# The skip term on TensorE and the gate on VectorE in a fused Mamba and FFN layer

## The chip, the cores and the metric

The kernel runs on one core of a Trainium2 chip. The metric is the device time of one execution in microseconds (us); the time of a kernel is the median of several runs.

## The reference

The input x has the shape 16 x 32 x 256 x 64. After a group normalisation it is read as 16 sequences of 2048 tokens with 256 channels. Each sequence goes through a Mamba block, a residual, a layer norm, an FFN with ReLU, a second residual and norm, a third norm, and two residuals with the input.

```python
def step(h, inp):
    d_t, B_t, C_t, u_t = inp
    dA = jnp.exp(d_t[..., None] * A)
    h = dA * h + (d_t * u_t)[..., None] * B_t[:, None, :]
    y = jnp.einsum('bdn,bn->bd', h, C_t)
    return (h, y)
_, ys = jax.lax.scan(step, h0, xs)
y = ys.transpose(1, 0, 2) + xi * Dp
y = y * jax.nn.silu(z)
return y @ out_proj_w.T
...
h = h + mamba(h, ...)
h = layer_norm(h, norm1_g, norm1_b)
y = jax.nn.relu(h @ ffn1_w.T + ffn1_b)
y = y @ ffn2_w.T + ffn2_b
h = layer_norm(h + y, norm2_g, norm2_b)
```

The change touches the two lines behind the scan: xi * Dp is added to the scan's result (the skip term; Dp is one number for each of 512 inner channels), and the sum is multiplied by silu(z) (the gate).

## The kernel before

The 16 sequences are cut into 64 chunks of 512 tokens, four to a sequence. For each chunk the state recursion is 64 scans on VectorE (DVE), one for each of 16 states and each of four blocks of 128 inner channels. Channels lie on the partitions and tokens along the free axis.

All engines run one written-out order, in periods of 64 steps. In the period of chunk c, four things are interleaved: the scans of chunk c ("scan"), the projections and convolution of chunk c+1 ("front"), what follows the scan of chunk c-1 ("back": skip term, gate, output projection, first norm, FFN), and the second and third norm, the residuals and the store of chunk c-2 ("end"). Each engine has a table of which step does which piece, so an instruction's place on its engine is fixed, and semaphores alone tie the engines together.

One step s of the scan part, with the lines of the profile:

- ScalarE (ACT) writes exp(delta * A) for step s+1 into one of two PSUM banks (L736, `decay`), as soon as the scan that read that bank is done.
- GpSimd (POOL) multiplies delta * u by B (L862, `times_b`), up to eight steps ahead of the scan.
- DVE scans (L1029, `scan`). The first chunk of a sequence starts from 0.0; the other three read a start value of each partition from `carry`.
- TensorE (PE) turns one 128-token tile of the state, so that tokens lie on the partitions (L507, `turn_h`, four transposes into one of two banks). Three of four tiles are multiplied by C and added into `y` by DVE (L1039 and L1042, `add_state`); PE turns a tile at step s, and DVE adds it at step s+1. The fourth tile is scaled by ACT (L745) and summed by PE (L515).

Of the back part the change touches this chain. At steps 10, 11, 13 and 14 PE turns the finished `y` back to channels on partitions, one block of 128 channels at a time, into a shared PSUM bank (L526, `turn_y`). At steps 12, 13, 15 and 16 DVE forms u * D + y from that bank into `u` (L1058, `skip`). At steps 21, 22, 24 and 25 POOL multiplies `u` by `sz`, which holds silu(z) (L886, `gate`). At steps 27 to 31 PE reads `u` for the output projection (L539). At steps 50 to 56 ACT writes the FFN's ReLU output `ff` (L775, `keep_ff`), and at steps 57 to 63 PE reads it (`ffn2`).

Of the end part it touches the residual input `xw`. SyncE (SP) loads it at step 1 of the period (`load_residual`); POOL scales it at steps 31 and 35 (L904) and adds it to the output at step 44 (L908).

At step 35 ACT takes the SiLU of the next chunk's u, with two loads of its function table, and at steps 51 and 57 softplus and the second SiLU likewise; `decay` waits behind them.

Of the kernel before, what the change touches and what calls it, by code (L numbers as in the profile page):

```python
# [22 lines left out]
ALU = mybir.AluOpType  # L23
ACT = mybir.ActivationFunctionType

P = 128
# [42 lines left out]
def layer_kernel(nc, x, consts, win_t, bin_c, convw, convb, wx, wc, wdt, alog, dpar, wout, n1g, n1b,  # L69
# [10 lines left out]
    with ExitStack() as ctx:  # L80
        def sb(name, shape, dt=F32):
            return ctx.enter_context(nc.sbuf_tensor(name, shape, dt))

        def sem(name):
            return ctx.enter_context(nc.semaphore(name))
# [17 lines left out]
        a_neg = sb("a_neg", [P, JB, NS])  # L103
        d_par = sb("d_par", [P, JB])
        w_out = sb("w_out", [P, JB, DM])
        n1_g = sb("n1_g", [P, FB])
# [40 lines left out]
        rrow = group_avg  # L147
        xw = sb("xw", [P, FB, T])
        o = xt[:, :, :].rearrange("p (f a) d -> p f (a d)", f=FB)
# [24 lines left out]
        scaled, y_summed, y_set = sem("scaled"), sem("y_summed"), sem("y_set")  # L174
        rdiag_set, rrow_set, skip_set, gated = sem("rdiag_set"), sem("rrow_set"), sem("skip_set"), sem("gated")
        ln_step, root_step, h1_set, ff_set, affine_step, o_set, resid_step = (
# [30 lines left out]
        def par(c):  # L207
            return c[1] % 2
# [52 lines left out]
        def _(sp):  # L261
# [38 lines left out]
            def load_residual(c):  # L300
                i, k = c
                wait(sp, resid_step, c, 3, 0)
                for f in range(FB):
                    sp.dma_start(xw[:, f, :].rearrange("p (v c) -> p v c", c=CH),
                                 x_nat[2 * i + k, f]).then_inc(xw_in, 16)
# [56 lines left out]
        def shared_bank(kind, k):  # L362
            return ps[:, FB0 + BANK_OF[(kind, k)], :]
# [3 lines left out]
        def _(pe):  # L367
# [50 lines left out]
            def back_read(k, c):  # L418

                if k < K_OUT:  # L420
                    wait(pe, skip_set, c, JB, k - K_YT + 1)
                elif k < K_N1T:
                    wait(pe, nrm_set, c, 3 * Q, 2 * (k - K_OUT + 1))
                elif k < K_FF1:
                    wait(pe, h1_set, c, FB, k - K_N1T + 1)
                elif k < K_FF2:
                    wait(pe, ff_set, c, MB, k - K_FF1 + 1)
                else:
                    wait(pe, nrm_set, c, 3 * Q, Q + 2 * (k - K_FF2 + 1))
# [88 lines left out]
            def back_bank(k):  # L518
                return shared_bank("back", k)

            def turn_y(c, j):
                wait(pe, summed, c, NS * QV, NS * QV)
                wait(pe, y_set, c, 1, 1)
                bank_free("back", K_YT + j, c)
                for q in range(Q):
                    mm = pe.transpose(back_bank(K_YT + j)[:, q * P:(q + 1) * P], y[:, par(c), q, j * P:(j + 1) * P],  # L526
                                      ident)
                mm.then_inc(back_mm, 1)

# [103 lines left out]
        def _(act):  # L633
# [13 lines left out]
            def back_bank(k):  # L647
                return shared_bank("back", k)
# [124 lines left out]
            def keep_ff(c, m):  # L773
                wait(act, back_mm, c, GB, K_FF1 + m + 1)
                act.activation(ff[:, m, :], back_bank(K_FF1 + m), ACT.Relu, bias=b_f1[:, m:m + 1]).then_inc(ff_set, 1)  # L775

# [62 lines left out]
        def _(pool):  # L839
# [42 lines left out]

            def gate(c, j):
                wait(pool, skip_set, c, JB, j + 1)
                wait(pool, silu_set, c, 2, 2)
                pool.tensor_tensor(u[:, par(c), j, :], u[:, par(c), j, :], sz[:, par(c), j, :],  # L886
                                   ALU.mult).then_inc(gated, 1)

            def affine2(c, k):
# [27 lines left out]
            def back_step(c, s):  # L917
                if s in (21, 22, 24, 25): gate(c, (21, 22, 24, 25).index(s))
                if s == 43: root(c, 0)
# [18 lines left out]
        def _(dve):  # L938
# [5 lines left out]
            dve.memset(mhalf[:, :], -0.5).then_inc(prep_dve, 1)  # L944
            dve.memset(xd[:, :], 1.0).then_inc(prep_dve, 1)
            dve.memset(carry[:, :, :], 0.0).then_inc(prep_dve, 1)
            dve.wait_ge(prep_act, 1)
# [102 lines left out]

            def skip(c, j):

                wait(dve, back_mm, c, GB, K_YT + j + 1)
                if j == 0:
                    wait(dve, front_mm, c, GF, G_C + 1)
                    wait(dve, du_set, c, JB, JB)
                w = u[:, par(c), j, :]
                dve.scalar_tensor_tensor(out=w, in0=w, scalar=d_par[:, j:j + 1],  # L1058
                                         in1=shared_bank("back", K_YT + j),
                                         op0=ALU.mult, op1=ALU.add).then_inc(skip_set, 1)  # L1060


# [32 lines left out]
            def back_step(c, s):  # L1095
                if ("back", s) in AGGR_AT: norm_aggr(c, AGGR_AT[("back", s)])
                if s in (12, 13): skip(c, s - 12)
                if s in (15, 16): skip(c, s - 13)
                if s in (30, 33): norm_stats(c, 0, (s - 30) // 3)
                if s == 62: norm_stats(c, 1, 0)  # L1100
# [73 lines left out]
```

## Time and profile before

| | |
|---|---|
| median of 3 runs | 9360.36 us (9350.65 to 9362.3) |
| profiled execution | 9356.22 us |
| its span, first to last instruction | 9354.4 us |
| mean granted TensorE clock | 0.917 |
| first scan, last scan's end | 192.51 us, 9263.9 us |

Busy time is that of an engine's own instructions. In the rows of groups, the two numbers behind the bar are the busy time of the group in us and the mean duration of one instruction in ns; behind the second bar stands the engine's idle time just before them, and what ended it. In a timeline the start, the duration and the engine come first, merged over the count behind the x; a bracket gives idle time before the instruction. Matrix products in fp32 stand as two instructions, transposes as one.

### The profile page before, as it was taken

The numbers are of one execution on the slowest core, as the hardware profiler recorded it, in microseconds if no ns is written. First come the engines' busy times: TensorE is split into PE (matmuls) and PEld (weight loads), VectorE is DVE, ScalarE is ACT, GpSimd is POOL, SyncE is SP. The second block draws the span as 40 slices with busy tenths as digits, with TensorE's granted clock in tenths as the row PEclk, the third lists the DMA queues.
The fourth block names the chain that finished last, engine by engine and source line by source line (L and its number), as shares of the span: only waits on it lengthen the run. The fifth ranks groups of instructions, "written<-read, shape, count | busy, mean of one in ns | idle before, by whom it ended". The sixth has DMA issues, their size and how long they took to land.

```text
span 9354.4 us, 111806 instructions
## 1 busy us (share of the span) xinstructions
PE 7461.8 (80%) x34344; PEld 4788.1 (51%) x34344; DVE 7982.4 (85%) x9948; ACT 5795.7 (62%) x8532; POOL 6933.6 (74%) x6468
## 2 busy tenths in 40 slices
PE   5778888788878888778888787887787887888886
PEld 4445555455545555455555555555455555555554
DVE  5888888888888888888888888888888889888886
ACT  2666666666666666666666666666666666666664
POOL 1677777777777777777777777777777777777776
PEclk8899989999999999999889999999999899999998
DMA  5111111111111111111111111111111111111111
GB/s 174 39 41 39 44 37 44 41 39 44 41 41 44 41 39 44 43 40 44 37 44 41 39 46 39 41 44 41 39 44 43 40 44 37 44 45 38 44 39 30
DMA packets 414744, 415.35 MB, mean 44 GB/s; under 512 B 280114, under 2 KB 347059, under 8 KB 414148
## 3 DMA queue, kind: packets, MB, share of 16 engines
q1 hardware_dynamic: 414148, 408.19, 14.2%
q8 instruction: 277, 4.54, 0.2%
q14 instruction: 319, 2.61, 0.1%
HBM read 372.48 MB, written 35.65 MB: 44 GB/s over the span
## 4 chain that ended last, share of the span: by engine, by line
PE 37%; DVE 24%; ACT 18%; issue 16%; POOL 4%; DMA 1%; DVEq 1%; SPq 0%; ACTq 0%; POOLq 0%
DVE h L1029 11%; PE ps L507 9%; DVE y L1042 8%; PE ps L539 5%; ACT ps L736 5%; PE ps L515 4%; PE ps L463 4%; PE ps L473 3%; POOL dbu L862 3%; PE ps L570 2%; PE ps L483 2%; ACT hs L745 2%; PE ps L491 2%; DVE st L1074 2%; ACT u L696 1%
## 5 line engine op out<-in xcount | busy, mean ns | idle before, releaser
L862 POOL TENSOR_TENSOR dbu<-du,bb 128x512 f32<-128x512 f32 x4096 | 5172.2, 1274 | 1516.7 <-DVE h L1029 1499.5
L736 ACT ACTIVATE ps<-delta,a_neg 128x512 f32<-128x512 f32 x4096 | 2814.4, 691 | 2589.9 <-DVE h L1029 2575.8
L1029 DVE TENSOR_TENSOR_SCAN h<-ps,carry,dbu 128x512 f32<-128x512 f32 x3072 | 3871.1, 1272 | 356.7 <-ACT ps L736 354.3
L507 PE MATMUL ps<-cst,h 128*128 128x128 f32 x16384 | 2726.1, 299 | 1774.1 <-ACT hs L745 1006.7
L507 PEld LDWEIGHTS ps<-cst,h 128*128 128x128 f32 x16384 | 2029.8, 153 | 3273.4 <-ACT hs L745 1265.8
L1042 DVE SCALAR_TENSOR_TENSOR y<-ps,cs,y 128x512 f32<-128x512 f32 x2880 | 2110.0, 733 | 691.3 <-PE ps L507 688.7
L1029 DVE TENSOR_TENSOR_SCAN h<-ps,dbu 128x512 f32<-128x512 f32 x1024 | 1228.0, 1211 | 154.5 <-ACT ps L736 120.9
L515 PE MATMUL ps<-hs,cst 128*128 128x512 f32 x2048 | 1137.7, 639 | 0.0
L463 PE MATMUL ps<-xn,w_in 128*128 128x512 f32 x2048 | 1074.3, 651 | 2.5 <-DVE v L1016 1.6
L745 ACT ACTIVATE hs<-ps,cs 128x512 f32<-128x512 f32 x1024 | 687.0, 671 | 9.9 <-PE ps L507 9.9
L870 POOL COPY carry<-h 128x4 f32<-128x4 f32 x768 | 145.7, 190 | 592.8 <-DVE h L1029 592.6
L463 PEld LDWEIGHTS ps<-xn,w_in 128*128 128x128 f32 x2048 | 378.6, 206 | 312.9 <-issue 277.2
L539 PE MATMUL ps<-w_out,u 128*128 128x256 f32 x2048 | 487.1, 381 | 7.1 <-POOL u L886 7.1
L558 PE MATMUL ps<-h,w_f 128*128 128x512 f32 x1024 | 489.3, 601 | 0.9 <-ACT h L770 0.9
L570 PE MATMUL ps<-w_f,ff 128*128 128x256 f32 x2048 | 484.2, 379 | 0.8 <-ACT ff L775 0.8
L849 POOL TENSOR_TENSOR du<-delta,u 128x512 f32<-128x512 f32 x256 | 317.4, 1273 | 196.7 <-ACT delta L728 185.7
L539 PEld LDWEIGHTS ps<-w_out,u 128*128 128x128 f32 x2048 | 381.0, 191 | 108.6 <-issue 60.8
L570 PEld LDWEIGHTS ps<-w_f,ff 128*128 128x128 f32 x2048 | 379.0, 190 | 101.5 <-issue 60.2
L1016 DVE SCALAR_TENSOR_TENSOR ps<-xi,w_cv,ps 128x512 f32<-128x512 f32 x512 | 381.8, 746 | 44.1 <-ACT ps L683 8.4
L491 PE MATMUL ps<-xd,w_dt 17*128 17x512 f32 x512 | 353.2, 775 | 0.7 <-ACT delta L723 0.7
L473 PE MATMUL ps<-u,w_x 128*112 128x512 f32 x512 | 348.9, 820 | 4.0 <-ACT u L696 4.0
L515 PEld LDWEIGHTS ps<-hs,cst 128*128 128x128 f32 x2048 | 341.9, 210 | 0.7 <-ACT hs L745 0.7
(102 smaller groups left out, 7674.3 us busy)
## 6 DMA issues: line engine op xcount, KB each, us to landing
bb<-b_rows SPq DMA_DIRECT2D x512, 512.0 KB, 3.6
xt<-in_x SPq DMA_DIRECT2D x64, 512.0 KB, 5.3
xw<-in_x SPq DMA_DIRECT2D x128, 256.0 KB, 5.2
out<-xt SPq DMA_DIRECT2D x128, 256.0 KB, 3.1
u<-in_x SPq DMA_DIRECT2D x8, 2048.0 KB, 8.2
sz<-in_x SPq DMA_DIRECT2D x8, 2048.0 KB, 11.0
b_rows<-xd SPq DMA_DIRECT2D x64, 32.0 KB, 3.8
w_in<-in_win_t SPq DMA_DIRECT2D x1, 1024.0 KB
```

The source lines that it names most:

```text
L463: mm = pe.matmul(bank("front", g), w_in[:, f, j * P:(j + 1) * P], xn[:, par(c), f, :], start=(f == 0), stop=(f == FB - 1))
L473: mm = pe.matmul(bank("front", G_XD)[0:96 + R, :], w_x[:, j, :], u[:, par(c), j, :], start=(j == 0), stop=(j == JB - 1))
L491: pe.matmul(bank("front", G_DT + j), w_dt[96:96 + R + 1, j * P:(j + 1) * P], xd[96:96 + R + 1, :], start=True, stop=True).then_inc(front_m ...
L507: mm = pe.transpose(turned_bank(n, q)[:, j * P:(j + 1) * P], state(c, n)[:, j, q * P:(q + 1) * P], ident)
L515: pe.matmul(ps[:, YS0, :], ident, hs[:, n % 2, :], start=(n == 0), stop=(n == NS - 1)).then_inc(y_summed, 1)
L539: pe.matmul(dst[:, r * DM:(r + 1) * DM], u[:, par(c), j, q * P:(q + 1) * P], w_out[:, j, :], start=(j == 0), stop=False)
L570: pe.matmul(dst[:, r * DM:(r + 1) * DM], ff[:, m, q * P:(q + 1) * P], w_f2[:, m, :], start=(m == 0), stop=False)
L736: act.activation(decay_bank(s), delta[:, par(c), j, :], ACT.Exp, scale=a_neg[:, j, n:n + 1]).then_inc(da_set, 1)
L745: act.activation(hs[:, n % 2, :], turned_bank(n, Q - 1), ACT.Identity, scale=cs[:, par(c), Q - 1, n:n + 1]).then_inc(scaled, 1)
L862: pool.tensor_tensor(dbu[:, n % 2, j, :], du[:, j, :], bb[:, g % 2, r, :], ALU.mult).then_inc(dbu_set, 1)
L1029: dve.tensor_tensor_scan(state(c, n)[:, j, :], decay_bank(s), dbu[:, n % 2, j, :], 0.0 if at_start(c) else carry[:, n, j:j + 1], ALU.mult, ...
L1042: dve.scalar_tensor_tensor(out=dst, in0=src, scalar=cn, in1=dst, op0=ALU.mult, op1=ALU.add).then_inc(summed, 1)
```

## The change

- `turn_y` keeps its four transposes, and PE then adds into the same bank a product of `d_diag` (a 128x128 diagonal matrix of D for the block, made once at the start) and `u` (128 x 512). The bank then holds y + D u.
- `skip` is gone. DVE's instruction in its place is the gate: it multiplies the bank by `sz` and writes `u`. POOL's gate is gone.
- `xw` becomes a view of the first half of `ff`. `load_residual` now also waits until the FFN of its chunk is read (`back_mm`), and `keep_ff` waits until the residual of the chunk before has been added (`resid_step`).

```diff
+        d_diag = sb("d_diag", [P, JB, P])
-        xw = sb("xw", [P, FB, T])
+        xw = ff[:, 0:FB, :]
@@ load_residual
                 wait(sp, resid_step, c, 3, 0)
+                wait(sp, back_mm, c, GB, GB)
@@ back_read
                 if k < K_OUT:
-                    wait(pe, skip_set, c, JB, k - K_YT + 1)
+                    wait(pe, gated, c, JB, k - K_YT + 1)
@@ turn_y
                 for q in range(Q):
-                    mm = pe.transpose(back_bank(K_YT + j)[:, q * P:(q + 1) * P], y[:, par(c), q, j * P:(j + 1) * P],
-                                      ident)
-                mm.then_inc(back_mm, 1)
+                    pe.matmul(back_bank(K_YT + j)[:, q * P:(q + 1) * P], y[:, par(c), q, j * P:(j + 1) * P], ident,
+                              is_transpose=True, start=(q == 0), stop=False, skip_group_check=True)
+                pe.matmul(back_bank(K_YT + j), d_diag[:, j, :], u[:, par(c), j, :], start=False, stop=True,
+                          skip_group_check=True).then_inc(back_mm, 1)
@@ keep_ff
                 wait(act, back_mm, c, GB, K_FF1 + m + 1)
+                wait(act, resid_step, after(c, -1), 3, 3)
@@ GpSimd
-            def gate(c, j):
-                wait(pool, skip_set, c, JB, j + 1)
-                wait(pool, silu_set, c, 2, 2)
-                pool.tensor_tensor(u[:, par(c), j, :], u[:, par(c), j, :], sz[:, par(c), j, :],
-                                   ALU.mult).then_inc(gated, 1)
-                if s in (21, 22, 24, 25): gate(c, (21, 22, 24, 25).index(s))
@@ VectorE
+            for j in range(JB):
+                dve.tensor_scalar(d_diag[:, j, :], ident, d_par[:, j:j + 1], None, ALU.mult)
-            def skip(c, j):
+            def gate(c, j):
                 wait(dve, back_mm, c, GB, K_YT + j + 1)
+                wait(dve, silu_set, c, 2, 2)
                 if j == 0:
-                    wait(dve, front_mm, c, GF, G_C + 1)
+                    wait(dve, front_mm, c, GF, GF)
                     wait(dve, du_set, c, JB, JB)
-                w = u[:, par(c), j, :]
-                dve.scalar_tensor_tensor(out=w, in0=w, scalar=d_par[:, j:j + 1],
-                                         in1=shared_bank("back", K_YT + j),
-                                         op0=ALU.mult, op1=ALU.add).then_inc(skip_set, 1)
+                dve.tensor_tensor(u[:, par(c), j, :], shared_bank("back", K_YT + j), sz[:, par(c), j, :],
+                                  ALU.mult).then_inc(gated, 1)
-                if s in (12, 13): skip(c, s - 12)
-                if s in (15, 16): skip(c, s - 13)
+                if s in (12, 13): gate(c, s - 12)
+                if s in (15, 16): gate(c, s - 13)
```

On PE, steps 8 to 15 of a chunk in mid-program stand so before (`cst` is the identity, `h` the state, `hs` the fourth tile, `w_in` the input projection's weight):

```order
L507 MATMUL ps<-cst,h 128x128 x12
L526 MATMUL ps<-cst,y 128x128 x4
L507 MATMUL ps<-cst,h 128x128 x4
L515 MATMUL ps<-hs,cst 128x512
L526 MATMUL ps<-cst,y 128x128 x4
L507 MATMUL ps<-cst,h 128x128 x4
L463 MATMUL ps<-xn,w_in 128x512 x2
```

The same place on PE in the changed kernel, whose lines are two higher:

```order
L528 MATMUL ps<-cst,y 128x128 x4
L530 MATMUL ps<-u,d_diag 128x512
L509 MATMUL ps<-cst,h 128x128 x4
L517 MATMUL ps<-hs,cst 128x512
L528 MATMUL ps<-cst,y 128x128 x4
L530 MATMUL ps<-u,d_diag 128x512
L509 MATMUL ps<-cst,h 128x128 x4
L465 MATMUL ps<-xn,w_in 128x512 x2
```

Each turned block of y has one product of 512 columns behind it, ahead of the next turning of the state. The third and the fourth block follow in the same way, each between two turnings of the state.

On DVE the same steps, 11 to 16, stand so before (the rows with `h` are the scans):

```order
L1042 SCALAR_TENSOR_TENSOR y<-ps,cs,y 128x512
L1029 SCALAR_TENSOR_TENSOR h<-ps,carry,dbu 128x512
L1058 SCALAR_TENSOR_TENSOR u<-u,d_par,ps 128x512
L1029 SCALAR_TENSOR_TENSOR h<-ps,carry,dbu 128x512
L1042 SCALAR_TENSOR_TENSOR y<-ps,cs,y 128x512
L1058 SCALAR_TENSOR_TENSOR u<-u,d_par,ps 128x512
```

In the changed kernel they stand so:

```order
L1041 SCALAR_TENSOR_TENSOR y<-ps,cs,y 128x512
L1028 SCALAR_TENSOR_TENSOR h<-ps,carry,dbu 128x512
L1057 TENSOR_TENSOR u<-ps,sz 128x512
L1028 SCALAR_TENSOR_TENSOR h<-ps,carry,dbu 128x512
L1041 SCALAR_TENSOR_TENSOR y<-ps,cs,y 128x512
L1057 TENSOR_TENSOR u<-ps,sz 128x512
```

Nothing on DVE has moved; one operation in four places is another one. The L1042 (now L1041) between the second scan and the second gate adds the tile that PE turns in the row L507 (now L509) ahead of the input projection.

## Rows read from the trace of the kernel before

**Rows 1.** The page's first part: busy time of each engine.

```profile
PE 7461.8 (80%) x34344; PEld 4788.1 (51%) x34344; DVE 7982.4 (85%) x9948; ACT 5795.7 (62%) x8532; POOL 6933.6 (74%) x6468
```

**Rows 2.** Groups of instructions by line, whole span.

```profile
L862 POOL TENSOR_TENSOR dbu<-du,bb 128x512 f32<-128x512 f32 x4096 | 5172.2, 1274 | 1516.7 <-DVE h L1029 1499.5 <-issue 0.2
L1029 DVE TENSOR_TENSOR_SCAN h<-ps,carry,dbu 128x512 f32<-128x512 f32 x3072 | 3871.1, 1272 | 356.7 <-ACT ps L736 354.3 <-issue 0.4
...
L1029 DVE TENSOR_TENSOR_SCAN h<-ps,dbu 128x512 f32<-128x512 f32 x1024 | 1228.0, 1211 | 154.5 <-ACT ps L736 120.9 <-POOL dbu L862 32.9
...
L539 PE MATMUL ps<-w_out,u 128*128 128x256 f32 x2048 | 487.1, 381 | 7.1 <-POOL u L886 7.1
...
L886 POOL TENSOR_TENSOR u<-u,sz 128x512 f32<-128x512 f32 x256 | 326.8, 1277 | 0.0
...
L526 PE MATMUL ps<-cst,y 128*128 128x128 f32 x1024 | 188.9, 317 | 3.1 <-ACT nrm L764 2.4
...
L1058 DVE SCALAR_TENSOR_TENSOR u<-u,d_par,ps 128x512 f32<-128x512 f32 x256 | 187.1, 731 | 4.5 <-PE ps L526 4.4
```

**Rows 3.** Timeline of PE, steps 11 and 12 of a chunk that begins at 1604.22.

```profile
1626.34 0.86 PE L507 MATMUL ps<-cst,h 128*128 128x128 f32 x4
1627.04 1.02 PE L515 MATMUL ps<-hs,cst 128*128 128x512 f32 x2
1627.90 0.60 PE L526 MATMUL ps<-cst,y 128*128 128x128 f32 x4
1628.34 0.60 PE L507 MATMUL ps<-cst,h 128*128 128x128 f32 x4
```

**Rows 4.** Timeline of DVE in the same chunk, step 13.

```profile
1630.40 0.73 DVE L1042 SCALAR_TENSOR_TENSOR y<-ps,cs,y 128x512 f32<-128x512 f32 x1
```

**Rows 5.** Timeline of PE, the same steps of a chunk that begins at 2177.89.

```profile
2200.39 1.06 PE L507 MATMUL ps<-cst,h 128*128 128x128 f32 x4
2201.24 1.92 PE L515 MATMUL ps<-hs,cst 128*128 128x512 f32 x2
2202.95 0.98 PE L526 MATMUL ps<-cst,y 128*128 128x128 f32 x4
2203.77 0.60 PE L507 MATMUL ps<-cst,h 128*128 128x128 f32 x4
```

**Rows 6.** Timeline of DVE in that chunk, step 13.

```profile
2204.45 0.72 DVE L1042 SCALAR_TENSOR_TENSOR y<-ps,cs,y 128x512 f32<-128x512 f32 x1
```

**Rows 7.** Stretches: length, busy us (instructions) by engine, PEclk, DMA share, GB/s.

```profile
2196.90:2203.70 6.80, 5.93 (x22) 4.79 (x23) 6.13 (x8) 4.58 (x9) 6.33 (x6) 0.50 0.20 74
...
1604.22:1747.54 143.32, 113.73 (x531) 72.18 (x530) 124.45 (x155) 90.66 (x136) 108.93 (x106) 0.94 0.13 41
2177.89:2321.27 143.38, 116.98 (x532) 75.21 (x531) 124.55 (x156) 90.83 (x136) 108.96 (x106) 0.90 0.13 41
1463.68:1604.22 140.54, 113.94 (x529) 72.95 (x528) 124.14 (x153) 90.09 (x134) 108.68 (x106) 0.93 0.14 42
2603.64:2747.67 144.03, 117.02 (x530) 74.23 (x529) 124.24 (x154) 90.20 (x134) 108.71 (x106) 0.91 0.14 41
```

**Rows 8.** Stretches of four chunks, first scan to first scan, and of fourteen times four.

```profile
3601.28:4167.55 566.27, 450.80 (x2116) 287.53 (x2115) 493.19 (x612) 361.70 (x535) 433.30 (x405) 0.94 0.14 42
1890.88:2464.64 573.76, 467.44 (x2116) 300.54 (x2115) 493.49 (x612) 362.30 (x535) 433.30 (x405) 0.90 0.14 41
744.00:8717.86 7973.86, 6445.97 (x29598) 4124.12 (x29597) 6906.53 (x8542) 5067.10 (x7464) 6066.47 (x5657) 0.92 0.14 42
```

**Rows 9.** Timeline of DVE, step 37 of the chunks that begin at 1463.68 and 2603.64.

```profile
1547.83 1.28 DVE L1029 TENSOR_TENSOR_SCAN h<-ps,carry,dbu 128x512 f32<-128x512 f32 x1 [2.12 <-ACT ps L736]
...
2688.06 1.28 DVE L1029 TENSOR_TENSOR_SCAN h<-ps,carry,dbu 128x512 f32<-128x512 f32 x1 [2.13 <-ACT ps L736]
```

**Rows 10.** Timeline of POOL and ACT in one period: last residual, first `ff`.

```profile
4821.33 2.35 POOL L908 TENSOR_TENSOR xt<-xt,xw 128x1024 f32<-128x1024 f32 x1
...
4851.27 0.69 ACT L775 ACTIVATE ff<-ps,b_f 128x512 f32<-128x512 f32 x1 [2.64 <-PE ps L558]
```

More of the change, by code:

```diff
@@ L174, in layer_kernel @@
         scaled, y_summed, y_set = sem("scaled"), sem("y_summed"), sem("y_set")
-        rdiag_set, rrow_set, skip_set, gated = sem("rdiag_set"), sem("rrow_set"), sem("skip_set"), sem("gated")
+        rdiag_set, rrow_set, gated = sem("rdiag_set"), sem("rrow_set"), sem("gated")
         ln_step, root_step, h1_set, ff_set, affine_step, o_set, resid_step = (
```

## The prediction

> **What bounds the kernel now.** The page's busy times come first [rows 1]: DVE has 85% of the span, PE 80%, POOL 74%, ACT 62%. No engine is full, so the reader has to look at who waits for whom, and that is in the groups [rows 2]. POOL's large group stands idle 1499.5 us for the scans, while the scans waited for POOL once, 32.9 us at the start. So POOL runs ahead and is no bound. The scans wait 354.3 + 120.9 us for ACT's decay. PE's own idle before the output projection is 7.1 us in one place, in the tail.
>
> Next are the stretches of whole chunks [rows 7, 8]. The chunks at 1604.22 and 2177.89 take 143.32 and 143.38 us, DVE busy for 124.5 of each, PE busy for 113.7 and 117.0, at a mean clock of 0.94 and 0.90. The same work takes 140.54 us in one chunk and 144.03 in another, and four chunks of a sequence 566.27 or 573.76. What differs is PEclk alone: it is at 1.0 or at 0.50, as in 2196.90 to 2203.70, that is at 2.4 or 1.2 GHz. Where the low stretches fall against the chunk's steps costs or saves up to 7.5 us for four chunks. The mean over fourteen sequences is 7973.86 / 14 = 569.56.
>
> **GpSimd loses the gate.** 256 instructions of 1277 ns [rows 2] are 327 us of POOL, 5.1 us per chunk. The cover is POOL's own idle time: scans do not wait for it. Worth 0, except in the tail. That DVE would run faster beside a POOL with less to do is shown by no row; 0 there too.
>
> **VectorE's operation.** `scalar_tensor_tensor` (731 ns) becomes `tensor_tensor`, 256 times. Both read the bank and one tensor of SBUF; the old one also read a value of each partition, `d_par`. No row has a `tensor_tensor` of this size on DVE. The nearest pair are the scans with and without such a value: 1272 against 1211 ns [rows 2]. So the price lies between 731 and 670; I take 670. The first gate's gain of a chunk is lost in the wait found below; the other three give 3 x 63 x 0.061 = 11.5 us, with 0 as the other bound.
>
> The row of the old operation has 731 ns. The Trainium skill ("VectorE: DVE Perf Modes", "The TRN2 errata") has measured 691 ns for an fp32 `tensor_tensor` of 512 elements; by that price the same three gates would give 7.6 us instead of 11.5, an estimate that moves the sum by 2. No run here shows it yet.
>
> **TensorE's product.** Four products of 128 x 512 per chunk. L515 is one such product: its successor starts 0.86 us later at the high clock (1627.04 to 1627.90, [rows 3]) and 1.71 later at the low one (2201.24 to 2202.95, [rows 5]). That adds 3.4 to 6.8 us of PE work per chunk, all of it in steps 10 to 14, where PE's order is fixed. Queued behind the first two products are the turnings of steps 11 and 12. Step 12's tile is what DVE adds at step 13. In the chunk at 1604.22:
>
> - The low clock ends within the L507 group of 1626.34: it takes 0.70 to the next start, between 0.85 (as in 2200.39 to 2201.24) and 0.44 (1627.90 to 1628.34), so the rise is at 1626.88.
> - The product starts at 1626.34 instead: 0.54 at low clock does 0.27 of its 0.86, the remaining 0.59 follow, end 1627.47.
> - Then the turning to 1627.91, L515 to 1628.77, the second block of y to 1629.21, its product to 1630.07, and the turning of step 12 to 1630.51. Its last row's end lies 0.16 behind (0.60 of duration for 0.44 of pace): 1630.67.
> - DVE took that tile at 1630.40 [rows 4]. With 0.04 for the semaphore it starts at 1630.71: **0.31 us late**. The first gate, a scan before it, has its product 1 us earlier and does not wait; the second, third and fourth have theirs before DVE comes to them.
>
> In the chunk at 2177.89 the clock rises at 2203.74 (L526 takes 0.82 where low pace is 0.85). The product runs whole at low clock to 2202.10, the turning to 2202.95, L515 (0.79 low, 0.46 high) to 2204.20, the second block to 2204.64, its product to 2205.50, the turning to 2205.94, end 2206.10, and DVE, which took it at 2204.45 [rows 6], comes **1.69 us late**.
>
> How many of each: a group of four rows of L526 lasts 0.60 at the high clock and 1.06 at the low one. 188.9 us in 256 groups [rows 2] make (188.9 - 256 x 0.60) / 0.46 = 77 groups at low clock. In the timeline they are the first block of y in 58 of 63 chunks and also the second in 19. So 19 x 1.69 + 39 x 0.31 = 44 us; with four scans shorter by 0.061 in the 14 or so first chunks of a sequence among the 39, 0.24 more each, **47 us**. Behind the late instruction stand the second gate and scan 14, and behind those ACT's decay and all else: DVE is full up to step 28, so the loss is carried on.
>
> **What is given back.** The chunk at 2177.89 has PE busy for 3.25 us more than that at 1604.22 and is 0.06 us longer: where a low stretch ends in steps 37 to 45, whatever reaches PE later does less of its work at the low clock. So a delay may be given back whole there, or not at all. I take half, the middle of these bounds: (47 - 11.5) / 2 = **+18 us**.
>
> **What is made worse.** The chunks at 1463.68 and 2603.64, both second in their sequences, reach step 37 at 84.15 and 84.42 us after their start [rows 9], 0.27 apart, and end 3.49 us apart [rows 7]. Six of the 15 second chunks are of the short kind, the first of them that in rows 7. A delay of 0.3 moves them to the long: **+20 us** (0 to 21).
>
> **The memory and the rest.** `keep_ff` must wait for the last residual: POOL began it at 4821.33 and ended 27.6 us before ACT wrote `ff` at 4851.27 [rows 10]; worth 0, and POOL comes there earlier without its gates. `load_residual` waits for the end of the FFN at step 63, some step later than now; its data is read at step 31. If that cover went, it would be POOL's 8 steps of lead. `d_diag` is made while the first sequences load. In the tail PE's wait of 7.1 us for POOL's gates [rows 2] goes, but PE does four products there: I take -2, with 0 and -7 as bounds.
>
> **Sum.** 18 + 20 - 2 = +36 on the profiled execution's 9356.22 us (span 9354.4): 9392. That execution lies 4 us below the median 9360.36, so against the median it is +32, or 0.34%. About 0.2% is what a measurement of this kernel can tell from no change.
>
> **Rivals.**
>
> 1. *All is given back.* For it: the pair 143.32 and 143.38. Against it: 140.54 and 144.03. Chunks keep their lengths, the tail gives 2: about 9355. Chance 0.25.
> 2. *Faster: the low clock moves out of the way.* The products fill some of PE's idle time at steps 14 to 17, and delays move every sequence into the 566.27 form. For it: the lengths change by steps at differences of a few tenths of a us. Against it: the delays go toward the longer form in the pair of rows 9. It decides if the first chunks keep out of the 573.76 form: 16 x (569.56 - 566.27) = 53, less 2: about 9301; with half the sequences 9328. Chance 0.20.
> 3. *Much slower: the long form everywhere.* 16 x (573.76 - 569.56) = 67 and the 1.69 of the low chunks not given back: 9423 to 9455. For it: 19 chunks already have the longer low stretch at step 10. Chance 0.10.
> 4. *The forecast*, 9372 to 9425. Chance 0.45.
>
> The range is 9325 to 9440: it leaves out half of rival 2 and most of rival 3, and holds the rest. The forecast's own range is 9372 to 9425. Faster by over 0.2% (under 9342): rival 2 and a little of rival 1, 0.23. Within 0.2%: most of rival 1 and the forecast's lower edge, 0.25. Slower (over 9379): 0.52.
>
> **What the profile will show.** PE busy up by some 200 us or more in a group of 512 instructions at the product's line; POOL down by 327; the gate's mean between 670 and 731 ns; a new wait of DVE for PE at the addition of step 13, 0.3 us in most chunks and 1.7 in some; no wait of ACT's `ff` for POOL. The prediction is wrong if that wait is missing, or if the second chunks of a sequence stay at 140.5 us, or if the share of low clock in steps 37 to 53 falls.

## The result, and the profile after

The changed kernel takes 9428.1 us (9424.4 to 9437.0, 4 runs) against 9359.39, a ratio of 1.0076 (95% interval 1.0059 to 1.0094): slower by 69 us. The forecast was 9392 with a range of 9325 to 9440. Direction and range hold, but the time lies outside the forecast's own 9372 to 9425; 36 us of the size are missing.

The page's first part, as [rows 1]:

```profile
PE 7604.2 (81%) x34856; PEld 4835.9 (51%) x34856; DVE 7971.4 (85%) x9952; ACT 5800.9 (62%) x8532; POOL 6628.1 (70%) x6212
```

The groups of the whole span that answer to [rows 2]:

```profile
L1041 DVE SCALAR_TENSOR_TENSOR y<-ps,cs,y 128x512 f32<-128x512 f32 x2880 | 2111.2, 733 | 782.5 <-PE ps L509 779.9
...
L542 PE MATMUL ps<-w_out,u 128*128 128x256 f32 x2048 | 484.2, 379 | 0.8 <-DVE u L1057 0.8
...
L530 PE MATMUL ps<-u,d_diag 128*128 128x512 f32 x512 | 283.7, 637 | 0.0
...
L779 ACT ACTIVATE ff<-ps,b_f 128x512 f32<-128x512 f32 x256 | 172.6, 674 | 12.7 <-PE ps L561 12.4
L1057 DVE TENSOR_TENSOR u<-ps,sz 128x512 f32<-128x512 f32 x256 | 172.5, 674 | 6.5 <-PE ps L530 6.5
```

The gate costs 674 ns where the skip cost 731. GpSimd's gates are gone (6933.6 us busy, now 6628.1), `ff` waits for TensorE alone, the output projection hardly waits. VectorE has less to do and is later: the additions at L1041 wait 780 us for turned tiles, where those of the kernel before waited 689:

```profile
L1042 DVE SCALAR_TENSOR_TENSOR y<-ps,cs,y 128x512 f32<-128x512 f32 x2880 | 2110.0, 733 | 691.3 <-PE ps L507 688.7
```

The timeline of TensorE in steps 11 and 12 of a chunk in mid-program, as [rows 3, 5], and of VectorE at its step 13, as [rows 4, 6]:

```profile
2205.21 1.29 PE L530 MATMUL ps<-u,d_diag 128*128 128x512 f32 x2
2206.33 0.60 PE L509 MATMUL ps<-cst,h 128*128 128x128 f32 x4
2206.77 1.02 PE L517 MATMUL ps<-hs,cst 128*128 128x512 f32 x2
2207.63 0.60 PE L528 MATMUL ps<-cst,y 128*128 128x128 f32 x4
2208.06 1.02 PE L530 MATMUL ps<-u,d_diag 128*128 128x512 f32 x2
2208.93 0.60 PE L509 MATMUL ps<-cst,h 128*128 128x128 f32 x4
```

```profile
2209.56 0.75 DVE L1041 SCALAR_TENSOR_TENSOR y<-ps,cs,y 128x512 f32<-128x512 f32 x1 [0.27 <-PE ps L509]
```

Product, turning, product, turning, and an addition that comes 0.27 us late: the walk of the prediction, which had 0.31. The next fence has stretches as [rows 7, 8]: a first and a second chunk of a sequence, four chunks, and fourteen times four.

```profile
2469.82:2613.12 143.30, 117.87 (x537) 75.41 (x536) 120.24 (x153) 90.76 (x135) 104.14 (x102) 0.93 0.13 41
2613.12:2756.54 143.42, 116.17 (x538) 73.28 (x537) 124.02 (x154) 90.30 (x134) 103.95 (x102) 0.94 0.13 41
3616.60:4190.04 573.44, 466.65 (x2147) 295.52 (x2146) 492.57 (x611) 362.21 (x534) 414.30 (x389) 0.94 0.13 41
746.11:8784.46 8038.35, 6553.97 (x30045) 4153.56 (x30044) 6896.35 (x8541) 5071.75 (x7464) 5799.20 (x5433) 0.93 0.13 41
```

Nearly every chunk now takes 143.3 to 143.4 us; the short ones of before are gone. By place in the sequence (means of fourteen) the first chunks went from 140.21 to 143.30, the second from 142.25 to 143.43, the third and fourth from 143.54 and 143.57 to 143.84 and 143.60. That is 43.3 + 16.5 + 4.6 us; with 2.1 ahead of the fourteen sequences and 1.6 behind them it makes the 68.2 us by which the span grew. The loss is in the first chunks above all: nine of the fourteen took 137.6 or 139.0 us before and five 143.2 to 143.7, and now all take 143.3.

The mean granted clock did not fall, it rose, from 0.917 to 0.927. Cutting the chunks of the fourteen sequences at the starts of their scans tells where the time went. Steps 13 to 16 take 20.7 us longer in all, the steps ahead of them and those from 17 to 36 take 22.2 less, and steps 37 to 53 take 66.1 more; the rest is unchanged. TensorE's time at the low clock (1.2 GHz) fell from 1263 to 1055 us, but inside steps 37 to 53 it rose, from 682 to 822. So the lateness of step 13 is back by step 37, and the loss is made behind it.

Here is the first chunk of the fifth sequence: stretches of the kernel before (its chunk begins at 2464.64), then of the changed kernel (2469.82).

```profile
2517.75:2521.16 3.41, 3.41 (x5) 1.24 (x6) 3.28 (x4) 2.28 (x4) 3.41 (x3) 0.50 0.42 154
2562.12:2565.53 3.41, 3.41 (x7) 1.64 (x8) 3.32 (x4) 2.38 (x4) 2.48 (x3) 0.50 0.00 0
```

```profile
2522.93:2526.34 3.41, 2.93 (x13) 1.45 (x12) 3.28 (x5) 2.28 (x5) 3.41 (x3) 1.00 0.41 154
2564.13:2577.78 13.65, 13.65 (x44) 8.81 (x43) 6.87 (x8) 5.54 (x10) 4.92 (x6) 0.50 0.02 7
```

And VectorE's timeline at its waits in the same two chunks, of before (steps 29, 42, 45) and of after (steps 13, 29, 42, 45):

```profile
2529.55 0.75 DVE L1042 SCALAR_TENSOR_TENSOR y<-ps,cs,y 128x512 f32<-128x512 f32 x1 [1.10 <-PE ps L507]
...
2560.67 0.75 DVE L1042 SCALAR_TENSOR_TENSOR y<-ps,cs,y 128x512 f32<-128x512 f32 x1 [2.08 <-PE ps L507]
...
2566.88 0.75 DVE L1042 SCALAR_TENSOR_TENSOR y<-ps,cs,y 128x512 f32<-128x512 f32 x1 [1.45 <-PE ps L507]
```

```profile
2496.09 0.75 DVE L1041 SCALAR_TENSOR_TENSOR y<-ps,cs,y 128x512 f32<-128x512 f32 x1 [0.65 <-PE ps L509]
...
2534.31 0.75 DVE L1041 SCALAR_TENSOR_TENSOR y<-ps,cs,y 128x512 f32<-128x512 f32 x1 [0.20 <-PE ps L509]
...
2567.03 0.75 DVE L1041 SCALAR_TENSOR_TENSOR y<-ps,cs,y 128x512 f32<-128x512 f32 x1 [3.39 <-PE ps L509]
...
2575.68 0.75 DVE L1041 SCALAR_TENSOR_TENSOR y<-ps,cs,y 128x512 f32<-128x512 f32 x1 [3.88 <-PE ps L509]
```

After, the chunk is 0.65 us late at step 13. The low stretch that lay at 53.1 us after the chunk's start is not there, so step 29 waits 0.9 us less, and the chunk comes to step 37 earlier than before, at 82.78 us instead of 83.21. Then it meets 13.65 us of low clock in steps 42 to 46, where TensorE is busy all the time, instead of 3.41, and waits 3.74 us longer in steps 42 and 45. A lateness of 0.65 us ends as 4.3 us.

The 13.65 us of low clock from step 42 or 43 are what the long first chunks have in common. The missing one at 53 us is not needed for it: four of the five long first chunks of the kernel before have both, and so have the ten (of fourteen) that take 143.3 to 143.4 us in e2 below, a kernel without products. What TensorE did as the clock fell differs. In the changed kernel the fall at 2564.13 comes inside the 32 products of 16 columns that make C, in the kernel before, at 2562.12, some 2 us behind their end (TensorE's rows, before and after):

```profile
2556.50 3.64 PE L483 MATMUL ps<-w_c,u 128*128 128x16 f32 x32
```

```profile
2561.56 4.50 PE L485 MATMUL ps<-w_c,u 128*128 128x16 f32 x32
```

### The profile page after: what moved, and what is told of

It reads as the page before. It is cut to its first block, busy times and chain, and to the rows that moved or that the text cites. A ratio compares the mean times of both kernels' runs of the same rounds, so it can differ in the third digit from the quotient of the medians.

```text
span 9422.6 us, 112893 instructions
## 1 busy us (share of the span) xinstructions
PE 7604.2 (81%) x34856; PEld 4835.9 (51%) x34856; DVE 7971.4 (85%) x9952; ACT 5800.9 (62%) x8532; POOL 6628.1 (70%) x6212
## 4 chain that ended last, share of the span: by engine, by line
PE 39%; DVE 25%; ACT 17%; issue 15%; POOL 1%; DMA 1%; DVEq 1%; SPq 0%; ACTq 0%; POOLq 0%
DVE h L1028 13%; PE ps L509 10%; DVE y L1041 7%; PE ps L542 5%; ACT ps L739 4%; PE ps L517 4%; PE ps L475 4%; PE ps L493 3%; PE ps L485 3%; PE ps L465 2%; PE ps L573 2%; ACT hs L748 2%; DVE st L1071 2%; ACT u L699 1%; ACT sz L705 1%
## 5 line engine op out<-in xcount | busy, mean ns | idle before, releaser
L509 PE MATMUL ps<-cst,h 128*128 128x128 f32 x16384 | 2689.0, 296 | 1705.8 <-ACT hs L748 945.0
L509 PEld LDWEIGHTS ps<-cst,h 128*128 128x128 f32 x16384 | 2013.1, 151 | 3327.6 <-ACT hs L748 1195.0
L1041 DVE SCALAR_TENSOR_TENSOR y<-ps,cs,y 128x512 f32<-128x512 f32 x2880 | 2111.2, 733 | 782.5 <-PE ps L509 779.9
L465 PE MATMUL ps<-xn,w_in 128*128 128x512 f32 x2048 | 994.5, 609 | 2.3 <-DVE v L1015 1.3
L465 PEld LDWEIGHTS ps<-xn,w_in 128*128 128x128 f32 x2048 | 353.0, 192 | 288.6 <-issue 252.1
L493 PE MATMUL ps<-xd,w_dt 17*128 17x512 f32 x512 | 381.0, 832 | 0.7 <-ACT delta L726 0.7
```

The source lines that it names most:

```text
L465: mm = pe.matmul(bank("front", g), w_in[:, f, j * P:(j + 1) * P], xn[:, par(c), f, :], start=(f == 0), stop=(f == FB - 1))
L493: pe.matmul(bank("front", G_DT + j), w_dt[96:96 + R + 1, j * P:(j + 1) * P], xd[96:96 + R + 1, :], start=True, stop=True).then_inc(front_m ...
L509: mm = pe.transpose(turned_bank(n, q)[:, j * P:(j + 1) * P], state(c, n)[:, j, q * P:(q + 1) * P], ident)
L1041: dve.scalar_tensor_tensor(out=dst, in0=src, scalar=cn, in1=dst, op0=ALU.mult, op1=ALU.add).then_inc(summed, 1)
```

## The experiments

Three theories stood. **Theory 1**: the first two products stand ahead of turned tiles that VectorE needs at once; this small lateness moves the later steps against the low stretches. **Theory 2**: the products cost by being there, since TensorE's added work moves the low stretches by itself. **Theory 3**: the gate on VectorE, its wait, or the FFN's memory is the cause. Each kernel was timed beside the kernel before (9348.60 to 9353.25 us).

### e1: the product alone

The product is added to the kernel before, with a matrix of zeros in place of `d_diag`.

```diff
+                pe.matmul(back_bank(K_YT + j), zero[:, :], u[:, par(c), j, :], start=False, stop=True,
+                          skip_group_check=True).then_inc(back_mm, 1)
```

> The kernel before, with one product more in each turning of y: a matrix of zeros times u is added into the bank (0 is added, the output is that of the kernel before); skip on VectorE, gate on GpSimd and the memory stay. Theory 1 (the product makes the step-13 add late, and the lateness moves the steps): about 9410 to 9440, and a mean wait of about 0.4 us at L1042 in step 13. Theory 2 (the product's work on TensorE changes where the low clock falls, and this lengthens the first and second chunks of the sequences): the same 9410 to 9440, with all chunks at 143.3 us. Theory 3 (the gate on VectorE, its wait for the last bank of the front group, or the FFN's memory is the cause): 9350 to 9370. The prediction's own sum, without the 11.5 us that the cheaper operation on VectorE gives: about 9400.

Measured: 9429.86 us, ratio 1.0080 (1.0063 to 1.0097). The product alone makes a loss as large as the whole change's; the skip, the gate and the memory of before are untouched in it. Theory 3 falls. Theories 1 and 2 gave the same figure here, so it does not part them.

### e2: everything but the product

```diff
-                pe.matmul(back_bank(K_YT + j), d_diag[:, j, :], u[:, par(c), j, :], ...)
```

> The kernel after, without the product of D and u (the term D u is left out of the result); the gate on VectorE and the memory stay as changed. Theories 1 and 2: no loss, 9340 to 9365, first chunks of the sequences at 137 to 140 us again. Theory 3: the loss stays, 9410 to 9430.

Measured: 9322.54 us, ratio 0.9966 (0.9953 to 0.9979). The rest of the change gains 30 us, more than was expected. The gate is 670 ns here, so 256 x 0.061 = 16 us are the operation's own; the remainder goes with third and fourth chunks of a shorter form (means 141.4 and 141.6 us), while first chunks get longer (141.7 for 140.2). The parts don't add up: 77 us lost in e1 less 30 gained here is not the change's 69.

### e4: the memory alone

```diff
-        xw = sb("xw", [P, FB, T])
+        xw = ff[:, 0:FB, :]
+                wait(sp, back_mm, c, GB, GB)
+                wait(act, resid_step, after(c, -1), 3, 3)
```

> The kernel before with the memory alone changed: the residual input in the FFN output's memory, its load behind the last bank of the back group, keep_ff behind the residual of the chunk before. Theories 1 and 2, and the prediction: 9345 to 9365, no new wait. Theory 3 (the memory): over 9380. If the memory gave the 30 us by which the change without the product was faster: 9322.

Measured: 9355.35 us, ratio 1.0004 (0.9994 to 1.0013). Worth nothing, as forecast.

### e3: the second product behind the turning of step 12

All products and all else of the changed kernel are kept; the second product of a chunk stands behind the tile that the step-13 addition needs, no longer ahead of it.

```diff
-                pe.matmul(back_bank(K_YT + j), d_diag[:, j, :], u[:, par(c), j, :], ...)
+                if j != 1: skip_term(c, j)
...
                 if s in (10, 11): turn_y(c, s - 10)
+                if s == 12: skip_term(c, 1)
```

> The kernel after, with the second of the four products of D and u moved behind the turning of step 12 in TensorE's order, so that the tile of the step-13 add is turned ahead of it. Theory 1: the wait of 0.43 us at step 13 goes and with it most of the loss, 9345 to 9375, first chunks at 137 to 140 us. Theory 2: the products are all still there, so 9410 to 9430, chunks at 143.3 us, although the wait at step 13 is gone.

Measured: 9261.2 us, ratio 0.9904 (0.9889 to 0.9918). One product that stands four transposes later is worth 167 us, and the kernel is faster than the one before, and by 61 us faster than e2, which has no products at all. So products on TensorE need not cost by being there, as theory 2 has it. The wait of step 13, 28.0 us over 63 chunks in the changed kernel, is 0. Theory 1 is right on the order, but the gain went 84 us past its best number: it is six times the wait. A third chunk of the fourth sequence, and the fourteen sequences:

```profile
2149.47:2289.47 140.00, 113.45 (x540) 72.22 (x538) 124.30 (x156) 90.50 (x136) 104.02 (x102) 0.96 0.14 42
...
739.83:8628.03 7888.20, 6418.76 (x30045) 4069.32 (x30044) 6898.47 (x8541) 5059.41 (x7464) 5792.33 (x5433) 0.95 0.14 42
```

### e9: that order, with the operations of before

The kernel of e1 with the second product placed as in e3.

> The kernel of e1 (the kernel before with a product of zeros in each turning; skip and gate on VectorE and GpSimd as before) with the second product behind the turning of step 12, as in e3. Theory 1 (the order in which the product stands ahead of the turning is what costs): the loss of e1 (9430) goes, 9270 to 9300, as e3 with the dearer operation on VectorE (64 x 4 x 0.057 = 15 us). If the gain of e3 came from the gate on VectorE and the freed GpSimd: 9340 to 9370. If the products on TensorE cost by themselves: over 9400.

Measured: 9373.07 us, ratio 1.0028 (1.0018 to 1.0037). The order wins 57 us of e1 back: the first chunks go from 143.4 to 139.4. But the third and fourth stay at 143.3 to 143.6, where e3 has 140.0 to 140.2. So theory 1's 9270 to 9300 was missed by 73 us, and the result stands next to the 9340 to 9370 that was set for a gain from VectorE's gate and the freed GpSimd. Most of what e3 has over e9 (112 us) is not the operation's 15 us; the table below has a candidate, a step 37 that comes 0.12 us earlier in e3. A kernel as e3 with the gate left on GpSimd was not tried.

### e5 and e6: a delay on VectorE alone

Nothing is added on TensorE; behind the scan of step 13 VectorE gets three copies (e5), or two multiplications (e6), of 40 columns.

```diff
                     if "scan" in parts: scan(c, s)
+                    if "scan" in parts and s == 13:
+                        for n in range(3): dve.tensor_copy(spare[:, n, :], ident[:, 0:40])
```

```diff
+                        for n in range(2): dve.tensor_tensor(spare[:, n, :], ident[:, 0:40], ident[:, 0:40], ALU.mult)
```

> The kernel before, with three small copies of 40 columns behind the scan of step 13 on VectorE (0.3 to 0.4 us in each chunk, into memory that nothing reads), nothing on TensorE. Theory 1: the delay alone brings the loss, 9400 to 9430, chunks at 143.3 us. Theory 2: the delay is given back at the waits of steps 37 to 45, 9355 to 9375, first chunks of the sequences at 137 to 140 us as before. Neither: 64 x 0.35 = 22 us kept whole, 9380.

> The kernel before, with two small multiplications of 40 columns behind the scan of step 13 on VectorE (about 0.18 us each by the rows of 16 columns, 0.36 us a chunk, into memory that nothing reads). It is the delay of e5 done with an operation that is not a copy. Theory 1 (what counts is how late VectorE is from step 13 on): first chunks at 143.3, 9400 to 9430, of which only 64 x 0.36 = 23 us are the instructions themselves. Theory 2: 9355 to 9380.

Measured: 9605.38 us (1.0275, 1.0260 to 1.0290) and 9529.95 us (1.0195, 1.0180 to 1.0211). Neither was the small delay that was meant: the operations took 1.38 and 1.44 us each, 253.5 and 179.1 us in all (the last section has the rows). So they don't test the small lateness, but they show a large one: 253 and 181 us longer for 253.5 and 179.1 us of work. Nothing of it was given back in the sum.

### e10 and e11: 0.4 us on VectorE alone

The delay is an operation that reads a bank, of the skip's form, ahead of the first gate in the kernel of e3 (e10) and ahead of the first skip in the kernel before (e11).

```diff
+                if j == 0:
+                    for n in range(2):
+                        dve.scalar_tensor_tensor(out=spare[:, n, :], in0=ident[:, 0:40], scalar=d_par[:, 0:1],
+                                                 in1=shared_bank("back", K_YT + j)[:, 0:40],
+                                                 op0=ALU.mult, op1=ALU.add)
```

> The kernel of e3 with two small operations of 40 columns on VectorE ahead of the first gate, which read the bank that this gate reads and write into memory that nothing reads: about 0.2 us each by the rows of 16 columns, 0.3 to 0.4 us a chunk, as late as the step-13 add was in the changed kernel; TensorE's program is that of e3. If the small lateness itself decides, by where step 37 then stands to the fall of the clock: chunks at 143.3, 9400 to 9440. If VectorE's lateness costs only what it takes: 9261 + 64 x 0.35 = 9283. If it is given back at the waits: 9255 to 9270.

> The kernel before with the same two small operations ahead of the first skip, nothing on TensorE. If a lateness of 0.3 to 0.4 us at step 13 alone does what the change did: first and second chunks of the sequences at 143.3, 9400 to 9440. If it costs only what it takes: 9350 + 22 = 9372. If it is given back at the waits of steps 37 to 45: 9345 to 9360.

Measured: e10 9365.19 us (1.0019, 1.0010 to 1.0029), e11 9396.26 us (1.0051, 1.0035 to 1.0068). The group of the delay in e10, and the same chunk of the sequence as above for e3:

```profile
L1064 DVE SCALAR_TENSOR_TENSOR spare<-cst,d_par,ps 128x40 f32<-128x40 f32 x128 | 25.4, 240 | 4.6 <-PE ps L534 4.6
```

```profile
2188.22:2331.60 143.38, 116.63 (x539) 73.54 (x538) 124.53 (x157) 90.69 (x136) 104.00 (x102) 0.94 0.13 41
```

25.4 us of operations cost e3 104 us, with TensorE's program unchanged. In e10 thirteen of fourteen first chunks keep 139.3, where the delay is swallowed by a wait at step 14; third and fourth chunks go from 140.0 to 143.4. Both results lie below the 9400 expected, since not all chunks are hit. In e11 the first chunks, which lose most in the change, rise only from 140.21 to 141.11 in the mean, not to 143.3: seven of the fourteen are long, and five of these have the form of the changed kernel, without the low stretch at 53 us and with 13.65 us of it from step 42 or 43. The timeline of VectorE at step 37 and the stretches behind it show how, for e3:

```profile
2233.05 1.28 DVE L1032 TENSOR_TENSOR_SCAN h<-ps,carry,dbu 128x512 f32<-128x512 f32 x1 [2.13 <-ACT ps L743]
```

```profile
2233.62:2237.03 3.41, 2.81 (x7) 1.73 (x8) 3.41 (x5) 3.00 (x6) 3.41 (x3) 0.50 0.01 2
2237.03:2240.45 3.42, 3.42 (x16) 1.84 (x15) 2.98 (x4) 1.79 (x4) 2.81 (x4) 1.00 0.62 151
```

and for e10:

```profile
2272.00 1.28 DVE L1033 TENSOR_TENSOR_SCAN h<-ps,carry,dbu 128x512 f32<-128x512 f32 x1 [2.13 <-ACT ps L744]
```

```profile
2272.38:2275.79 3.41, 2.62 (x7) 1.53 (x8) 3.41 (x5) 3.00 (x7) 3.41 (x3) 0.50 0.00 0
2275.79:2279.20 3.41, 3.41 (x9) 1.69 (x8) 1.77 (x2) 1.68 (x4) 2.98 (x4) 0.50 0.71 154
```

In e3 the scan of step 37 begins 0.57 us ahead of the fall of the clock, and the clock is back after 3.41 us. In e10 it begins 0.38 us ahead, and the clock stays low for 6.83. The next low stretch, from step 42 or 43, differs in the same way (e3, then e10):

```profile
2247.28:2250.69 3.41, 3.41 (x8) 1.69 (x8) 3.41 (x4) 2.24 (x4) 2.34 (x3) 0.50 0.00 0
```

```profile
2286.03:2292.86 6.83, 6.83 (x16) 3.20 (x15) 4.95 (x5) 3.27 (x6) 3.78 (x4) 0.50 0.00 1
```

Both together are 6.83 us more at half the clock, 3.4 us of TensorE's work, and the chunks differ by 3.38. The third chunks of the fourth sequence side by side (times in us):

| kernel | step 37 after the chunk's start | fall after step 37 | low for | chunk |
|---|---|---|---|---|
| e2 | 83.43 | 0.51 | 3.41 | 139.81 |
| e3 | 83.58 | 0.57 | 3.41 | 140.00 |
| e9 | 83.70 | 0.42 | 6.83 | 143.31 |
| before (third sequence) | 83.71 | 0.38 | 6.83 | 143.32 |
| e10 | 83.78 | 0.38 | 6.83 | 143.38 |
| after | 83.82 | 0.25 | 6.83 | 143.37 |

The row of the kernel before is from its third sequence. In its fourth the clock falls 0.22 us ahead of that scan, with the long stretch too.

The next count is over the second to fourth chunks of ten kernels (before, after, e1 to e4, e9 to e12; from the second sequence on, without the last two chunks), wherever the clock fell within 1 us of that scan's start. With the fall at less than 0.48 us behind the start, or ahead of it, there are 312 chunks with a mean of 143.5 us, 308 of them with the longer low stretch; at 0.48 to 0.65 us, 85 chunks with a mean of 140.1, all with the short one. The stretch from step 42 or 43 was the longer one, 6.83 us, in all the 308, and 3.41 us in the 89 with the short one. Fifteen at 0.77 to 0.80, all in e1, have the short one at step 37 but take 144.2. A tenth of a microsecond decides 3.4.

Coming early is no better. First chunks of the same kernels with the fall at 0.53 to 0.69 us (78) all take 138.8 to 139.4. At 0.80 to 1.04 all 18 take 143.3 to 143.9, at 1.05 to 1.10 eleven of 21 are short, at 1.13 to 1.35 three of 32. The kernel before has 0.62 in its first chunks of 139.0 us, the changed kernel 1.26 to 1.35.

The small products of C sort all kinds of chunk. In these kernels the clock falls 45 times more than 0.5 us ahead of their end, and stays low for 13.65 us each time; 311 times within 0.5 us of it, for 6.83 each time; 158 times 1.5 to 2 us behind it, for 3.41 each time; and 52 times 2 to 2.5 us behind, for 3.41 in 20 and 13.65 in 32. This is a count and no test: no run moved these products alone.

### e7 and e8: TensorE kept busy at step 36

Four products of 512 columns, overwritten later, fill the gap in which TensorE waits for ScalarE at step 37: in the kernel before (e7) and in that of e3 (e8).

```diff
+                for _ in range(4):
+                    pe.matmul(bank("front", G_XD)[0:96 + R, :], w_x[:, 0, :], xn[:, par(c), 0, :], start=True, stop=True)
...
+                if s == 36: keep_busy(c)
```

> The kernel before, with four products of 512 columns more on TensorE at the end of step 36, in the gap of 3.7 us in which it waits for ScalarE; they go into the x_proj bank and are overwritten there. VectorE's and ScalarE's programs are those of the kernel before. If the length of a chunk is set by where the low clock falls around steps 37 to 46, most chunks drop from 143.3 to about 139 us: 9120 to 9250. If TensorE's clock there does not matter: 9350 to 9365. If the products come at the low clock, 4 x 1.71 us, they push the tiles of step 37 back: 9400 to 9550.

> The kernel of e3 (the changed kernel with the second product behind the turning of step 12) with the four products more at the end of step 36 of e7. If the low clock around step 37 is what is left to win, all chunks at 139 us or less: 9050 to 9200. If not: 9255 to 9270. If the products come at the low clock and push back step 37: over 9300.

Measured: e7 9315.51 us (0.9965, 0.9952 to 0.9978), e8 9328.21 us (0.9977, 0.9965 to 0.9989). Better than before, far short of the hope, and e8 worse than e3. In the third chunk of e7 that begins at 1583.95, step 37 and what follows:

```profile
1667.64:1671.05 3.41, 3.13 (x12) 1.25 (x11) 3.40 (x4) 3.00 (x6) 3.41 (x3) 1.00 0.00 0
1678.20:1691.85 13.65, 13.65 (x43) 8.47 (x42) 8.42 (x9) 6.73 (x11) 5.76 (x6) 0.50 0.11 36
```

The clock stays high through step 37, and 10.6 us behind that step's start it falls for 13.65 us, while TensorE works without a gap. The fall comes inside the small products of C. The low stretch was moved, not removed. Why e8 is worse than e3 was not looked into.

### e12: the second product one more step later

```diff
-                if s == 12: skip_term(c, 1)
+                if s == 13: skip_term(c, 1)
...
-                if s in (12, 13): gate(c, s - 12)
+                if s in (12, 14): gate(c, s // 2 - 6)
```

> The kernel of e3 with the second product one step later on TensorE (in step 13, ahead of the third block of y) and the second gate one step later on VectorE (step 14 instead of 13), so that the input projection of step 12 and the tile of the step-14 add no longer stand behind that product. In e3 the second chunk of each sequence reaches step 37 0.40 us ahead of the fall of the clock, where the other chunks come 0.5 to 0.7 us ahead of it, and takes 144.0 instead of 139.2 to 140.0. If that margin decides: the waits of step 14 (0.16 us a chunk) go, second chunks 140.6, 16 x 3.4 = 54 us less, about 9205. If the margins come out otherwise by as little, a low stretch is added in other chunks: 9300 or more. If neither: 9250 to 9262.

Measured: 9261.23 us, ratio 0.9902 (0.9885 to 0.9918), as e3. The waits of step 14 did not go (0.10 us before the addition and 0.05 before the moved gate, in the mean, for 0.16), step 37 came only 0.02 to 0.05 us earlier, and the second chunks stay at 144.0. So it tests the rearrangement, not the margin in second chunks.

## Why the prediction was right, and what it missed

- **GpSimd's gate, worth 0, and the memory, worth 0**: neither makes the loss (e1), and the memory alone changes nothing (e4). That a GpSimd with less to do gives nothing was not tried by itself.
- **The operation, 670 ns taken**: 674 measured, 670 in e2. The Trainium skill's 691 ("VectorE: DVE Perf Modes", "The TRN2 errata") is too high for this form, which reads one input from a bank; the bound from the scans was the better one.
- **The products' lateness at step 13**: the walk was right, the count was not. 0.31 and 1.69 us were forecast, with 0.55 (0.31 + 0.24) in first chunks. Measured are 0.24 to 0.33 in 42 chunks, 0.63 to 0.70 in 15, 1.67 to 1.75 in 4 and none in 2, in all 28.0 us instead of 47: 1.69 was put on 19 chunks, and came in 4.
- **Half given back, +18**: this step failed. Giving back is no share. By step 37 the whole 20.7 us of steps 13 to 16 is back, as in rival 1; what follows depends on how step 37 and the steps behind it lie to the falls of the clock. The common third and fourth chunks are 0.02 to 0.03 us longer; their 4.6 us lie mostly in three chunks of 146.5, each with a wait of 1.67, against two of 146.0 to 146.1 before. e5 and e6, with far larger delays, gave back nothing.
- **Second chunks become long, +20**: 16.5 in the fourteen sequences, right in mechanism and nearly in size.
- **First chunks: no term at all, measured +43.3.** This is what is missing. The pair in [rows 9] was read for second chunks only. First chunks flip the other way round: they arrive at step 37 earlier, farther ahead of the fall, and have 13.65 us of low clock in steps 42 to 46, as five of them had before.
- **The tail, -2**: +1.6 behind the fourteen sequences, which one execution of each kernel can't tell from no change.

That the time fell into the range is in part luck: the term that is missing is larger than the whole sum of 36. The time came into rival 3's span (9423 to 9455, chance 0.10), and by its mechanism in part: four chunks take 573.44 us, as the long form's 573.76 [rows 8]. But the mean clock in them is 0.94, not 0.90, so it is not that form; other places are low. The prediction's three signs of error did not appear: the wait is there, the second chunks left 140.5 us, and the share of low clock in steps 37 to 53 rose, from 32% to 38% over the fourteen sequences (from 6.83 us to 17.06 in the first chunk shown).

That the place of one product turns the change from a gain into a loss is shown (e3 against the changed kernel); with the operations of before it accounts for 57 us of e1's 77 (e9). That 0.4 us on VectorE alone can cost four times itself is shown too (e10, in third and fourth chunks). For the first chunks, where most of the loss is, it is argued: with lateness alone (e11, 0.4 us where the change has 0.65) they have under a third of it, so the products' own place in TensorE's order may do the rest. What makes the clock fall where it does, and why the cuts lie near 0.48 and 0.7 us, stays open.

## What to carry to other kernels

When work is added to an engine off the bound, look at what stands right behind it in that engine's order and who waits for it: here the same products, with one of them behind the urgent tile, turned a loss of 0.8% into a gain of 1.0%. Where a period repeats and TensorE's clock changes within it, price a small lateness, or a small gain, by where it puts the later bursts against the low stretches, for every kind of period apart, not by its own length or by a share. And a mean clock that rises says nothing of the time: the changed kernel has less low clock in all than the kernel before, but more of it in steps 37 to 53, and is slower.

## What the runs showed of the hardware

The delays of e5 and e6 showed a wait that no semaphore names. The timeline of VectorE and GpSimd in e6, at step 13 of the third chunk of the fourth sequence:

```profile
2233.47 2.36 POOL L895 TENSOR_TENSOR nrm<-nrm,n_b 128x1024 f32<-128x1024 f32 x1
2234.37 2.73 DVE L1121 TENSOR_TENSOR spare<-cst 128x40 f32<-128x40 f32 x2
...
2235.78 2.49 POOL L863 TENSOR_TENSOR dbu<-du,bb 128x512 f32<-128x512 f32 x2
2237.02 0.74 DVE L1043 SCALAR_TENSOR_TENSOR y<-ps,cs,y 128x512 f32<-128x512 f32 x1
```

Two multiplications of 40 columns stand as busy for 2.73 us. Apart, the first runs from 2234.37 to 2235.88 and the second to 2237.10; GpSimd's instructions end at 2235.82 and 2237.04. So each ended 0.06 us behind the end of GpSimd's instruction, as 126 of the 128 did, and 188 of e5's 192 copies ended 0.04 us behind one. Their groups in e6 and e5:

```profile
L1121 DVE TENSOR_TENSOR spare<-cst 128x40 f32<-128x40 f32 x128 | 179.1, 1437 | 0.0
```

```profile
L1121 DVE COPY spare<-cst 128x40 f32<-128x40 f32 x192 | 253.5, 1375 | 0.0
```

An operation of the same 40 columns that reads a bank and one tensor of SBUF took 240 ns in e10, where 126 of the 128 ran wholly inside an instruction of GpSimd. The Trainium skill ("SBUF — State Buffer", "Who interferes with whom") states that VectorE's copies in a fast mode, and its operations with two inputs in SBUF, share ports with GpSimd, and that of two instructions the one that comes second is blocked; the two forms here agree, with 1.44 and 1.38 us against 0.24, though no row tells whether the copies ran in such a mode. The profile counts the wait as busy time. The gate reads a bank and one tensor of SBUF, and none of its 256 instructions shows such a wait: they take 661 to 692 ns. A gate with both inputs in SBUF was not tried.
